# Masked attention on one core: the maximum over the keys as a running element-wise maximum of four chunks

### Which function is being tuned?

```python
h = jnp.maximum(_layernorm(x, axis=-1), 0.0)
q = h @ Wq.T
k = h @ Wk.T
v = h @ Wv.T
mask = adj.T
scores = jnp.where(mask, q @ k.T, -1e30)
attn = jax.nn.softmax(scores, axis=1)
attn = jnp.where(mask, attn, 0.0)
out = x + attn @ v
```

### Which lines change?

The eight chunks of a group are no longer reduced with a strided view. A buffer `run_max` holds four chunks by 256 queries. The first two segments of a block are combined into it by one element-wise maximum over 128x1024; each later segment is folded in by one more. After the last one the four chunks are folded to two and then to one, `block_max`. Each of these instructions waits for the one before it, as they write in place. The order of the work on VectorE is otherwise the same.

```diff
--- before.py
+++ after.py
@@ -122,7 +122,7 @@
         rstd = sb("rstd", [P, CHUNKS], F32)
         shift_x = sb("shift_x", [P, CHUNKS], F32)
 
-        group_max = sb("group_max", [P, GROUPS, Q], F32)
+        run_max = sb("run_max", [P, SEG_CHUNKS, Q], F32)
         block_max = sb("block_max", [P, Q], F32)
         query_max = sb("query_max", [P, QT], F32)
         sums = sb("sums", [P, QT], F32)
@@ -522,12 +522,18 @@
 
             def max_over_group(b, par, g):
                 dve.wait_ge(scores_masked, SEGS * b + 2 * g + 2)
-                step(dve.reduce_max(group_max[:, g, :],
-                                    score[par][:, g * GC:(g + 1) * GC, :].rearrange("p c q -> p q c"), AX_X))
+                first, second = (score[par][:, s * SEG_CHUNKS:(s + 1) * SEG_CHUNKS, :] for s in (2 * g, 2 * g + 1))
+                if g == 0:
+                    step(dve.tensor_tensor(run_max[:, :, :], first, second, ALU.max))
+                else:
+                    step(dve.tensor_tensor(run_max[:, :, :], run_max[:, :, :], first, ALU.max))
+                    step(dve.tensor_tensor(run_max[:, :, :], run_max[:, :, :], second, ALU.max))
 
             def max_over_chunks():
-                dve.reduce_max(block_max[:, :], group_max[:, :, :].rearrange("p g q -> p q g"),
-                               AX_X).then_inc(block_max_ready, 1)
+                half = SEG_CHUNKS // 2
+                step(dve.tensor_tensor(run_max[:, 0:half, :], run_max[:, 0:half, :], run_max[:, half:, :], ALU.max))
+                dve.tensor_tensor(block_max[:, :], run_max[:, 0, :], run_max[:, 1, :],
+                                  ALU.max).then_inc(block_max_ready, 1)
 
             def max_over_partitions(b):
 
@@ -574,7 +580,7 @@
                                                   v_scale_row[:, :], ALU.mult, ALU.mult))
                     dve.tensor_tensor(y[:, t, :], attn[:, t, :], x_res[:, t, :], ALU.add).then_inc(tile_y_ready, 1)
 
-            STAGE_STEPS = GROUPS + 2
+            STAGE_STEPS = 2 * GROUPS + 2
 
             def stage_1():
```

### Where does the old version spend its time?

The page is one execution under the profiler, slowest core; times in us unless marked ns, Lnnn a source line. Parts: engine busy times, 40 slices in busy tenths (PEclk is TensorE's granted clock), DMA queues, the critical chain, the costliest instruction groups (busy, mean ns, idle before and its releaser), DMA issues.

```text
span 771.1 us, 15508 instructions
## 1 busy us (share of the span) xinstructions
PE 749.1 (97%) x6726; PEld 664.2 (86%) x6726; DVE 663.7 (86%) x524; ACT 310.0 (40%) x223; POOL 399.5 (52%) x159
## 2 busy tenths in 40 slices
PE   6979999999999999999999999999999999999898
PEld 5868787888888888888888888888888888888787
DVE  6986999898888888998888889888888889888964
ACT  3664344423443344334433442344334433443372
POOL 4224475656546554664556455654655466454421
PEclk8999999999999999999999999999999999999999
DMA  9200120020303011030303002030301102000001
GB/s 308 61 0 18 39 70 1 14 70 1 82 2 83 1 40 43 5 77 0 82 0 81 0 14 68 0 82 0 82 0 41 41 9 74 1 29 2 28 1 42
DMA packets 79587, 30.66 MB, mean 40 GB/s; under 512 B 66496, under 2 KB 79552, under 8 KB 79552
## 3 DMA queue, kind: packets, MB, share of 16 engines
q1 hardware_dynamic: 79552, 30.15, 14.7%
HBM read 25.95 MB, written 4.19 MB: 39 GB/s over the span
## 4 chain that ended last, share of the span: by engine, by line
PE 84%; DVE 13%; issue 2%; ACT 1%; DMA 0%; DVEq 0%
PE seg_ps L766 38%; PE acc_ps L799 13%; PE acc_ps L801 12%; PE acc_ps L800 12%; DVE group_max L525 4%; PE g_ps L755 3%; DVE score L519 2%; DVE score L543 2%; DVE stats L475 1%; PE seg_ps L799 1%; PE seg_ps L801 1%; PE seg_ps L800 1%; PE max_ps L782 1%; PE seg_ps L793 1%; DVE hT_lo L502 1%
## 5 line engine op out<-in xcount | busy, mean ns | idle before, releaser
L311 POOL TENSOR_TENSOR p_lo<-score,p_hi 128x2048 f16<-128x2048 f32 x60 | 245.3, 4088 | 285.5 <-ACT p_hi L418 285.5
L412 ACT ACTIVATE score<-score,log_p_scale,neg_a_norm 128x2048 f32<-128x2048 f32 x64 | 134.0, 2094 | 395.0 <-DVE score L543 394.9
L799 PE MATMUL acc_ps<-v_hi,p_hi 128*128 128x257 f16 x960 | 263.5, 274 | 0.3 <-POOL p_lo L311 0.3
L801 PE MATMUL acc_ps<-v_hi,p_lo 128*128 128x257 f16 x960 | 262.5, 273 | 0.0
L800 PE MATMUL acc_ps<-v_lo,p_hi 128*128 128x256 f16 x960 | 261.7, 273 | 0.0
L525 DVE TENSOR_REDUCE group_max<-score 128x256 f32<-128x2048 f32 x64 | 242.9, 3795 | 2.1
L519 DVE COPY_PREDICATED score<-edges,seg_ps 128x1024 f32<-128x1024 uint8 x128 | 167.3, 1309 | 63.5 <-PE seg_ps L766 61.7
L766 PE MATMUL seg_ps<-gT_hi,hT_hi 128*128 128x256 f16 x1024 | 196.1, 273 | 2.3 <-DVE score L519 2.3
L766 PE MATMUL seg_ps<-gT_hi,hT_lo 128*128 128x256 f16 x1024 | 196.2, 273 | 0.0
L766 PE MATMUL seg_ps<-gT_lo,hT_hi 128*128 128x256 f16 x1024 | 196.1, 273 | 0.0
L543 DVE SCALAR_TENSOR_TENSOR score<-max_ps,score 128x2048 f32<-128x2048 f32 x64 | 146.3, 2287 | 5.8 <-PE max_ps L782 4.3
(11 more groups left out here) (89 smaller groups left out, 392.3 us busy)
## 6 DMA issues: line engine op xcount, KB each, us to landing
edges<-in_adj SPq DMA_DIRECT2D x16, 1024.0 KB, 5.9
score<-in_x SPq DMA_DIRECT2D x8, 512.0 KB, 8.0
x_res<-in_x SPq DMA_DIRECT2D x16, 256.0 KB, 5.9
out<-y SPq DMA_DIRECT2D x15, 256.0 KB, 2.2
p_hi<-in_Wq SPq DMA_DIRECT2D x1, 256.0 KB, 3.7
p_hi<-in_Wk SPq DMA_DIRECT2D x1, 256.0 KB, 4.8
p_hi<-in_Wv SPq DMA_DIRECT2D x1, 256.0 KB, 6.1
out<-y SPq DMA_DIRECT2D x2, 128.0 KB, 1.7
```

The source lines that it names most:

```text
L311: pool.tensor_tensor(p_lo[:, chunks, :], score[par][:, chunks, :], p_hi[:, chunks, :], ALU.subtract).then_inc(lo_ready, 1)
L412: act.activation(group, group, ACT.Exp, bias=log_p_scale[:, 0:1], scale=neg_a_norm[:, 0:1]).then_inc(exp_ready, 1)
L799: pe.matmul(sums_ps(b, t)[:, 0:D + 1], p_hi[:, c, tile], v_hi[:, c, 0:D + 1], start=(c == 0), stop=False)
L801: return pe.matmul(sums_ps(b, t)[:, 0:D + 1], p_lo[:, c, tile], v_hi[:, c, 0:D + 1], start=False, stop=(c == CHUNKS - 1))
```

### What were the times without the change?

| what | value |
|---|---|
| time, median of 3 runs | 772.34 us (772.22 to 772.45) |
| the profiled execution: its own time | 772.93 us |
| its span | 771.1 us |
| granted TensorE clock, mean | 0.991 |
| TensorE busy | 749.1 us (97%) |
| VectorE busy | 663.7 us (86%) |
| GpSimd busy | 399.5 us (52%) |
| ScalarE busy | 310.0 us (40%) |
| chain that ended last | TensorE 84%, VectorE 13%, issue 2%, ScalarE 1% |

### Faster or slower?

New time over old: 1.0115, so slower.

The changed kernel takes 781.24 us (median of 4 runs, 780.52 to 781.59) where the kernel before takes 772.28 us beside it: 1.0115 times as long, 95% interval 1.0097 to 1.0132. It is 9.0 us slower, outside the predicted range and on the other side. The span of the profiled execution is 779.7 us against 771.1.

A forecast was written before the change was run, and what follows sets the result against it. TensorE was taken to bound the body, busy for 97% of the span. Gains of 2.7 us in the prologue, 4.2 in waits of turn_max and 1.6 from the clock made 8.5 us: 763.9 us, range 760.5 to 768.0.

The forecast's parts named there:

- The price of a fold: Each element-wise maximum was estimated at 1.2, 0.65 or 0.4 us, for 1,024, 512 or 256 columns.
- the sum: Gains of 2.7 us in the prologue, 4.2 in waits of turn_max and 1.6 from the clock: 8.5 us.
- some 7.4 us of VectorE a block: In each block, cheaper maxima were to free this much VectorE time, nearly all of it gained as idle time.
- a faster maximum buys nothing in the body: In the body TensorE is the limit and VectorE waits for it at most masks: no gain there.
- The prologue: Before the steady blocks, TensorE's 4.2 us wait for hT_lo was to shrink, counted as 2.7 us.
- The waits for the maximum: TensorE's two waits of turn_max, the longer of 2.3 us in the tail, were both to close: 4.2 us.
- the clock: After the prologue's stall and in the tail, about half of some 3.6 us lost should return: 1.6 us.
- The rival: In 16 blocks element-wise maxima delay GpSimd's split; TensorE waits 0.5 us each for p_lo: 774 us; slower 0.04.

### Why was the prediction wrong?

The kernel was to gain 8.5 us and lost 9.0. The main cause: the element-wise maxima (the folds) read two operands from SBUF, and such an instruction of VectorE and a GpSimd instruction that reads SBUF run one after the other. Four times in each block but the last GpSimd makes the low half of the weights, `p_lo`, by a subtraction of 4.1 us (the split), and the splits fall on the folds: 42 of the 112 folds over 1,024 columns took 1.59 to 5.03 us instead of 1.2, and each of them began under a split and ended 1.07 to 1.09 us behind its end. With the split replaced by a zero fill, and the same folds in the same order, the kernel took 760.19 us instead of 781.24, 21 us less; the same fill in the kernel before changed nothing (772.21 us). VectorE was busy 142 us less (549.4 against 691.6). The Trainium skill, "SBUF — State Buffer", section "Who interferes with whom", says that a VectorE instruction with two SBUF inputs contends with a GpSimd instruction that reads SBUF, but not with one that only writes it, and that `tensor_reduce` never does on this chip. The traces agree: folds of 1.22 us stretched to 5.0 under the split, and were unharmed by a memset; the strided reductions stayed at 3.8 us.

The step that failed is the one from the price of a fold alone to VectorE time gained: the sum had no term for a meeting with GpSimd, neither in the steady blocks nor in the tail.

- **The price of a fold** (1.2, 0.65 and 0.4 us, by the rate of VectorE's subtraction of the maximum, the shift, 2.29 us for 2,048 columns) was right where nothing blocks: 1.22, 0.69 and 0.42. But the shift reads one operand from PSUM, so its row could not show what two SBUF operands meet. From there the step to some 7.4 us of VectorE a block turned into idle time failed: VectorE's busy time rose from 663.7 to 691.6 us.
- **That a faster maximum buys nothing in the body** was right: from stage 2 to stage 15 the kernel before takes 572.0 us and the changed one with the zero fill 572.6. But the body was taken as unable to lose, and with the split in place these 13 stages take 580.9 us, 8.9 more, the largest loss. A blocked fold delays VectorE's scaling of the sums, `attn`, and TensorE waits for it up to 0.8 us in 11 stages, 7.0 us in all.
- **The prologue** did gain: the waits for `hT_lo` fell from 4.2 to 1.5 us, the 2.7 counted, the lower clock behind them went, and stage 2 was reached 6.5 us earlier. That gain needs block 1 as well: with folds in block 0 alone stage 2 was reached 3.8 us earlier, and 1.8 us reached the end.
- **The waits for the maximum** (TensorE, ahead of the transpose of a block's maxima) were both to close, 4.2 us in all. The one at the end of stage 1 fell only from 1.8 to 1.3 us. The one in the tail, counted as a gain of 2.3 us and some of the clock, grew to 6.0: the last block's folds stood under the splits, a longer run of matmuls at the lower clock followed, and from stage 15 to the end the kernel lost 6.2 us. With strided reductions put back in the last block alone the kernel took 776.13 us, 5.1 less.
- **The rival** of the prediction named these two instructions and these two engines, but let GpSimd be the one that is held up and TensorE the one that waits for `p_lo`; slower had 4 in 100. GpSimd's split did lengthen, from 4.09 to 4.38 us in the mean, and TensorE did not wait for it; it was VectorE that paid. GpSimd was idle for nearly half of the span and VectorE for a tenth, which fits this, though no run varied it. Nor do the rival's terms add up to its end: 16 times 0.5 us against a gain of 8.5 comes to about 772 us, not to 774.
- **The sum without the exclusion** was too small, not too large: 8.5 us against 12.0 measured with the zero fill in both kernels (by the profiled executions 9.1 us were gained ahead of stage 2 and 4.1 behind stage 15). Left out were TensorE's waits for the masks (2.3 us, then 0.4), and the clock was undercounted: TensorE's busy time fell by 4.5 us, from 749.1 to 744.6, where 1.6 had been counted (half of the 3.6 us named would be 1.8).

The trace of the kernel before held a warning. At its end VectorE itself splits `p_lo`, from two SBUF operands, beside GpSimd's last addition; here VectorE and then GpSimd of that kernel:

```profile
753.98 2.28 DVE L549 TENSOR_TENSOR p_lo<-score,p_hi 128x2048 f16<-128x2048 f32 x1
756.93 2.61 DVE L549 TENSOR_TENSOR p_lo<-score,p_hi 128x2048 f16<-128x2048 f32 x1 [0.67 <-ACT p_hi L418]
```

```profile
719.46 1.28 POOL L319 TENSOR_TENSOR y<-attn,x_res 128x512 f32<-128x512 f32 x1
...
754.15 3.24 POOL L319 TENSOR_TENSOR y<-attn,x_res 128x512 f32<-128x512 f32 x1 [13.72 <-DVE attn L561]
```

The addition takes 3.24 us instead of 1.28 and ends 1.13 us behind VectorE's first split; the second split then takes 2.61 us instead of 2.28. The other 14 additions took 1.27 to 1.28 us. A row with an unusual duration is where to look for such a meeting.

What stays open: how the meetings of folds and splits fall in each stage was not worked out in advance. An edit that scaled the sums ahead of one shift (2.29 us), to spare TensorE the wait for `attn`, did so, and moved a blocked fold in front of `gT_lo`, which the next block's scores need: 804.0 us.

### What carries over to other kernels?

Before giving VectorE an element-wise instruction with both operands in SBUF, look at what GpSimd reads from SBUF at that time: its price is its own time, here 1.2 us, and on top what is left of GpSimd's instruction, here up to some 4 us. A strided reduction at a higher price alone (here 3.8 us for a group, where folds take 1.2 or 2.4) can be the cheaper one: it reads one operand, and here it never waited for GpSimd. A blocked instruction showed here as a busy one with a long duration, not as a wait, so compare the shortest and the longest of a group before believing its mean.

### What did the runs show of the hardware?

The exclusion holds in both directions and goes by who began: a fold of 1.22 us begun under a split ended 1.07 to 1.09 us behind the split's end (42 of 42 long ones), and a split begun under a fold took 4.64 to 5.06 us (28 of them), where the others took 4.06 to 4.09. On GpSimd's side one operand read is enough: with a copy of 1.89 us in place of the split, folds begun under it ended 1.06 to 1.09 us behind it, and the kernel took 761.99 us. A memset is harmless: with one in place of the split every fold but one took 1.20 to 1.23 us. On VectorE's side the shift, with one operand in PSUM and one in SBUF, kept 2.27 to 2.29 us throughout, and the strided reduction, with its one operand in SBUF, 3.77 to 3.85 us beside the split. Spans on GpSimd are rough in the profile, but the ends of the folds mark the same instants on VectorE.

By the profile GpSimd took 4.09 us to subtract over 2,048 columns and 1.89 to 1.91 us to copy them to float16, little more than the 1.81 us of a memset.
